# A layer of attention and routed experts: 71 row tiles written out, in place of 72 with a loop over sixteen

### What is the reference?

```python
xn = layernorm(x)
# attention: 16 heads of 16, causal
a = softmax(mask(q @ k.T / 16)) @ v @ w_o
# experts
p = softmax(xn @ gate_w.T)                  # 8192 x 8
w, idx = top_k(p, 2);  w = w / (sum(w) + 1e-9)
routed = zeros(8192, 8).at[rows, idx].set(w)
gate, up = split(einsum('th,ehq->teq', xn, gate_up_proj))
y = einsum('teq,eqh->teh', silu(gate) * up, down_proj)
out = x + a + sum(y * routed[:, :, None], axis=1)
```

### What was edited?

`USED_TILES` is 2 x 8192 / 256 + 8 - 1 = 71. All walks over the tiles end there, and `every_tile`, which wrote out tiles 0 to 15, looped twice over sixteen tiles (16 to 47) and wrote out tiles 48 to 71, now writes out tiles 0 to 70. The list of slots in memory and the table of experts keep their 72 tiles.

```diff
+USED_TILES = 2 * TOK // TS + EXPERTS - 1
+assert (2 * TOK) % TS == 0 and USED_TILES <= SLOT_TILES
...
         def every_tile(eng, step):
 
-            for n in range(2 * GI):
-                step(n, n % GI, n // GI, n // GI // 2, n // GI % 2)
-            with eng.Fori(0, (PROJ_END // GI - 3) // 2) as i:
-                for x in range(2):
-                    for r in range(GI):
-                        step(2 * GI * i + (2 + x) * GI + r, r, 2 * i + 2 + x, i + 1, x)
-            for n in range(PROJ_END - GI, SLOT_TILES):
+            for n in range(USED_TILES):
                 step(n, n % GI, n // GI, n // GI // 2, n // GI % 2)
...
         def last_ones(n, k):
-            return isinstance(n, int) and n >= SLOT_TILES - k
+            return isinstance(n, int) and n >= USED_TILES - k
...
-            for n in range(SLOT_TILES):
+            for n in range(USED_TILES):
                 scatter(n)
             for r in range(YR):
-                pool.wait_ge(scattered[r], 16 * HALVES * SLOT_TILES // YR)
+                pool.wait_ge(scattered[r], 16 * HALVES * len(range(r, USED_TILES, YR)))
...
-            y_copy(SLOT_TILES - 1, GI - 1, SLOT_TILES // GI - 1)
+            y_copy(USED_TILES - 1, (USED_TILES - 1) % GI, (USED_TILES - 1) // GI)
...
-            down_product(SLOT_TILES - 1, 1, expert_of(SLOT_TILES - 1))
+            down_product(USED_TILES - 1, (USED_TILES - 1) % 2, expert_of(USED_TILES - 1))
```

### What does the profiler show before the change?

One profiled execution on the slowest core, in us unless ns is written; L12 is line 12 of the kernel. 1 busy time (PEld: TensorE's weight loads), 2 busy tenths in 40 slices (PEclk: granted clock), 3 DMA queues, 4 the chain that ended last, 5 costly groups with the idle time before them and its releaser, 6 DMA issues. The chain is left out here.

```text
span 1997.8 us, 55532 instructions
## 1 busy us (share of the span) xinstructions
PE 1888.3 (95%) x21036; PEld 941.2 (47%) x21037; DVE 1589.0 (80%) x1892; ACT 1542.7 (77%) x3285; POOL 781.4 (39%) x1140
## 2 busy tenths in 40 slices
PE   6997799999999999999999999899999979999997
PEld 3554233334333333333433333788788853343433
DVE  7775999999999999999999998343334339999994
ACT  4664298899899989999989898555455659999984
POOL 4443123131634435244362644233333444334340
PEclk9998599999999999999999999899999989999999
DMA  5886335221441414414244241656564435626242
GB/s 176 257 256 164 74 128 167 103 42 24 115 90 50 108 42 105 87 50 100 48 110 88 63 108 39 211 169 195 175 209 143 122 82 146 155 88 172 76 131 85
DMA packets 166539, 237.39 MB, mean 119 GB/s; under 512 B 22473, under 2 KB 121046, under 8 KB 166292
## 3 DMA queue, kind: packets, MB, share of 16 engines
q1 hardware_dynamic: 147652, 180.82, 34.9%
q0 software_dynamic: 13056, 33.71, 4.7%
q10 hardware_dynamic: 5584, 19.42, 2.5%
HBM read 131.36 MB, written 103.82 MB: 118 GB/s over the span
## 5 line engine op out<-in xcount | busy, mean ns | idle before, releaser
L1629 ACT ACTIVATE prob<-pS 128x512 f32<-128x512 f32 (+3 forms) x2560 | 1175.6, 537 | 132.7 <-PE pS L1698 111.6
L1428 DVE TENSOR_REDUCE part_max<-pM 128x2 f32<-128x1024 f32 (+1 forms) x1024 | 1150.7, 1184 | 74.2 <-PE pM L1670 51.8
L1715 PE MATMUL pO<-prob,v_op 128*32 128x128 f32 (+3 forms) x9344 | 677.3, 377 | 8.6 <-POOL prob L1372 6.8
L1698 PE MATMUL pS<-q_op,k_op 50*128 50x512 f16 (+3 forms) x2560 | 646.5, 354 | 3.1 <-ACT prob L1629 1.6
L1670 PE MATMUL pM<-k_op,q_op 48*128 48x512 f16 (+3 forms) x2560 | 555.3, 359 | 35.3 <-DVE part_max L1428 14.9
L1698 PEld LDWEIGHTS pS<-q_op,k_op 50*128 50x128 f16 x2560 | 185.1, 93 | 443.3 <-ACT prob L1629 375.7
L1372 POOL TENSOR_SCALAR_AFFINE_SELECT prob<-prob 128x512 f32<-128x512 f32 x256 | 162.7, 637 | 443.9 <-ACT prob L1629 442.7
L1715 PEld LDWEIGHTS pO<-prob,v_op 128*32 128x32 f32 x9344 | 198.0, 108 | 283.8 <-issue 202.9
L2045 PE MATMUL pGU<-xgT,v_low 128*128 128x256 f16 x1728 | 204.7, 276 | 6.6 <-issue 4.2
L1670 PEld LDWEIGHTS pM<-k_op,q_op 48*128 48x128 f16 x2560 | 137.5, 94 | 110.9 <-DVE part_max L1428 56.2
L2045 PEld LDWEIGHTS pGU<-xgT,v_low 128*128 x1728 | 168.6, 99 | 38.1 <-issue 10.6
(11 more groups left out here) (179 smaller groups left out, 1442.1 us busy)
## 6 DMA issues: line engine op xcount, KB each, us to landing
slot_d<-clear ACTq DMA_DIRECT2D x36, 516.0 KB, 2.7
split_d<-parts SPq DMA_DIRECT2D x64, 256.0 KB, 2.6
rows<-xn_d SPq DMA_DIRECT2D x64, 256.0 KB
v_low<-y_d SPq DMA_DIRECT2D x32, 512.0 KB, 6.2
q_op<-split_d SPq DMA_DIRECT2D x96, 128.0 KB, 4.7
k_op<-split_d SPq DMA_DIRECT2D x96, 128.0 KB, 7.5
rows<-slot_d SPq DMA_DIRECT2D x36, 258.0 KB
xg<-slot_d SPq DMA_DIRECT2D x36, 258.0 KB, 2.8
```

Of the source, the lines that this page charges most:

```text
L1428: nc.vector.tensor_reduce(part_max[c % 2][:, :, pairs[0], qt % QT, slot], pM[bank][:, :, 0:w], AX.X, ALU.max).then_inc(bank_read[bank], 1)
L1629: nc.scalar.activation(prob[s % RING][:, h, w0:CH], pS[score_bank(GH * s + h)][:, w0:CH], ACT.Exp, scale=kappa).then_inc(exp_done, 1)
L1698: nc.tensor.matmul(pS[score_bank(GH * s + h)][:, w0:CH], k_op[u][rows, i, kt * P:(kt + 1) * P], q_op[u][rows, i, c * CH + w0:(c + 1) * CH] ...
L1715: last = nc.tensor.matmul(pO[h * VW:(h + 1) * VW, w0:w1], v_op[u][:, kt, h, :], prob[s % RING][:, h, w0:w1], start=kt == 0 and w0 == 0, st ...
```

### How long did it take before?

| what | value |
| --- | --- |
| median of three executions | 1998.92 us (1997.19 to 1999.82) |
| the profiled execution | 1999.52 us, its span 1997.8 us |
| instructions | 55532 |
| busy share of the span | TensorE 95%, VectorE 80%, ScalarE 77%, GpSimd 39% |
| matmuls of gate and up (L2045) | x1728, 204.7 us busy |
| down products (L2058) | x864, 106.2 us busy |
| first gate and up matmul to last down product | 1253.9 to 1626.2 us from the start |

### What was expected?

The prediction took TensorE to bound the kernel where the change acts: 1998.9 - 4.4 (tile without a token) - 5.9 (back-edge) = 1988.6 us, with nothing allowed for added code; range 1985.5 to 1992.5 us.

### Did it help?

Run time went down by 0.53%.

The changed kernel takes 1988.69 us (median of six executions, 1984.79 to 1991.25), the kernel before 1999.37 us (median of six, 1997.19 to 2002.01). The ratio is 0.9947, 95% interval 0.9934 to 0.9959, so 8.2 to 13.2 us were won.

What follows compares the result with a forecast made beforehand.

Steps and rivals of the forecast that it cites:

- TensorE bounds the stage, so what leaves its stream leaves the end time: Experts' middle: TensorE busy 69.95 of 70 us, so time removed there shortens the kernel unless something new makes TensorE wait.
- One late tile less, 4.4 us: End of the experts' tiles: the 72nd tile holds no token; removing it saves one late tile's 4.44 us, counted as -4.4.
- The loop's one jump back (the back-edge), 5.9 us: Between the loop's two turns of sixteen tiles: that tile needs 11.10 us, the next 5.24; writing out saves 5.9 us.
- The step that put it down to the jump: At the loop's back-edge tile: the whole 5.86 us difference was assigned to the jump and the clock dropping behind it.
- The clock that drops behind the pause: Gate and up matmuls after the 4.16 us idle take 4.32 us; the clock drop was counted within the 5.86 us.
- Sixteen more tiles of code, no price: Written-out tiles replacing the loop: nothing allowed for bringing in the added code, at most one or two gaps of 0.54 us.
- The way to a slower kernel that was named: Straight code fetched late: thirty-two tiles each pay 0.54 us, 17.3 against 10.3 won, about 2006 us; slower by over 0.2%: 0.03.

### Why was the prediction right, and where it was too simple?

The main cause of the gain: TensorE bounds the experts' stage, and the change takes two things out of its stream, one tile without a token in it (4.44 us) and the pause after its one jump back over sixteen tiles, with the slow matmuls behind it (5.86 us). The stage became 10.61 us shorter in the profile, and the medians differ by 10.7 us.

**TensorE bounds the stage, so what leaves its stream leaves the end time.** It held. In 70 us of the stage's middle TensorE is busy for 69.95 us before the change and 69.55 after, ScalarE for 40.15 and 39.58.

**One late tile less, 4.4 us.** The tile taken away shows in the trace as it was forecast: late tiles follow each other after 4.43 us, 4.44 before, and there is one fewer. With the tile removed alone and the loop kept, the stage was 3.58 us shorter, 4.44 less what the slow tiles behind the pause cost on top in that run; its time fell by 4.4 to 9.4 us, which is too wide to confirm the size by itself.

**The loop's one jump back (the back-edge), 5.9 us.** The size was right: the tile behind it fell from 11.10 to 5.24 us. With 72 tiles, written out on all engines, the kernel took 1993.34 us against 2000.63 us of the kernel before, ratio 0.9964. With TensorE alone written out and the other engines looping, the stage was 5.87 us shorter; with TensorE alone looping, the tile took 11.00 us and the time didn't move (ratio 0.9996). So the pause is TensorE's own. The step that put it down to the jump was too simple: with TensorE looping four times over eight tiles, it jumped back three times without any pause, and the kernel took 1992.8 us, ratio 0.9968, as good as written out. So the jump by itself cost nothing that shows. What differed is what had to be brought in again: the queue that brings in instructions carried 172 packets with the loop over sixteen tiles, 169 with TensorE written out, and 158 with the loop over eight. That the target sixteen tiles back was no longer at hand, and that the pause is the wait for it, fits all of this; the profile doesn't show what TensorE waited for.

The Trainium skill, "Runtime: NRT & Kernel Launch", section "Instruction fetch mechanics", says that fetching runs ahead in a straight line, and that a taken branch whose target is outside the two pages then held has to wait for a fetch. The trace agrees that a long way back costs a wait: 4.16 us of idle time behind the jump over sixteen tiles, none behind jumps over eight. On TensorE it doesn't agree on two pages, which at the section's 256 instructions to a block makes an estimated 512 instructions: the jumps over eight tiles went back over at least 768 instructions. Here the measurement decides.

**The clock that drops behind the pause.** It was rightly counted as part of the 5.86 us, and the trace before shows it. Windows of the kernel before, behind the jump (length, busy times, and as the third number from the end TensorE's granted clock):

```profile
1425.00:1427.00 2.00, 2.00 (x12) 1.42 (x10) 0.00 (x0) 0.15 (x1) 0.00 (x0) 0.50 0.67 222
1427.00:1430.00 3.00, 3.00 (x32) 2.71 (x31) 0.75 (x1) 1.66 (x3) 0.00 (x0) 0.97 0.95 274
```

After 4.16 us of idling the clock stands at 0.50, which is 1.2 of 2.4 GHz, and the 24 matmuls of gate and up take 4.32 us in place of 2.78. So 1.54 us of the 5.86 are the clock's, and the pause of 4.16 us makes up nearly all the rest.

**Sixteen more tiles of code, no price.** (They are fifteen: 56 tiles stood in the code before, 71 after.) It held nearly: the small pauses between tiles add up to 2.14 us, 1.69 before, with 0.31 and 0.43 us as the two longest that the profile lists. Over seven kernels these sums go from 1.69 to 3.45 us, with the largest where TensorE kept its loop, so the 0.45 us can't be put down to TensorE's written-out code. The way to a slower kernel that was named, a pause of 0.54 us in each tile written out, did not come about.

**What wasn't foreseen.** The first three tiles became 0.64 us shorter. They took 17.85 us before and 17.21 after, and 17.52 to 18.07 us in the five other variants; that the change shortens them is not shown. It and the small pauses nearly cancel, which is luck. So is the closeness of the time, 1988.69 us measured against 1988.6 forecast: the six executions alone spread over 6.5 us.

### What carries over to other kernels?

A loop on the engine that bounds a stage should be short enough that its body is still at hand when it jumps back; here jumps back over eight tiles (768 matmuls and weight loads) showed no cost, and one over sixteen (1536) cost 5.9 us. If it can't be short, write out that engine alone: with TensorE written out and the other engines looping, the tile behind the jump took the same 5.24 us as with all written out. And count what the worst input can fill before rounding a trip count up: here a tile that can never hold a row cost the same 4.44 us as the late tiles beside it.

### What did the runs show of the hardware?

- TensorE jumped back over eight tiles three times with no idle time, and over sixteen tiles with 3.73 to 4.16 us of it in three kernels. Where between the two the limit lies was not tried.
- The price of such a pause changes with the clock behind it: a pause of 3.73 us was followed by 5.30 us for the 24 matmuls, at a granted clock of 0.50 throughout; one of 4.16 us by 4.32 us, at 0.63 on the mean.
- VectorE's jump back in its loop over the same tiles cost it 0.26 us, for which no engine waited.
- A loop on TensorE over eight tiles brought in 11 packets of instructions fewer than the same tiles written out (158 against 169); the loop over sixteen brought in 3 more (172).
- Small pauses between tiles came with and without loops: 1.69 us in all before, 2.58 us with 72 tiles written out on all engines, 3.45 us with TensorE looping and the others written out. Which tiles have them differs from kernel to kernel. What sets that stays open.
